# Streaming weights and indices from DRAM, and moving three pieces of work between GpSimd, VectorE and the DMA queue

### What does this kernel compute?

```python
# layer 0, per image
off = einsum('nchw,oc->nohw', gn(x), w_grid) + b_grid          # 9 taps, 2 coordinates
out = conv3x3_stride3(bilinear(gn(x), base + tap + off), w_conv)
x   = x + out
# layer 1, per image
y  = silu(groupnorm(conv3x3(gn(x))))
h  = layernorm(y);  xm, z = split(h @ in_proj);  xm = silu(depthwise3x3(xm))
for k in range(4):                                             # four directions, L = 16384 steps
    dt = softplus(dt_w[k] @ dts + dt_b[k])
    hst = hst * exp(dt * A[k]) + (dt * u) * B[k]               # 128 channels x 16 states
    out_y[k] = sum_n(hst * C[k]) + D[k] * u
y2 = layernorm(sum_k(out_y[k])) * silu(z)
x  = x + (y + y2 @ out_proj) + y
```

### Which lines change?

The weights and indices of the next image are stored to DRAM at the end of `stage_norm_and_positions`, and a row of each is loaded per chunk by SP in `stage_scans`, in place of the copies by ScalarE (`take_weights`) and VectorE (`indices`). `dt_u` goes from GpSimd to VectorE, one pair behind `finish_dt`. GpSimd's nine gathers of a row, one ahead of each product and one at the end, are issued as three groups of three ahead of the products of pairs 1, 4 and 7. In layer 1 the residual's load goes to the convolution stage, its arithmetic to VectorE at the end of each turn of the layernorm stage, and its store follows each turn.

```diff
@@ -195,12 +195,14 @@
 
-def stage_norm_and_positions(nc, io, keep, img, wts, idx):
+def stage_norm_and_positions(nc, io, keep, img, wts, idx, spill=False):
+
...
     PAR = H * 2 * TAPS
+    STEPS_OF_INDEX, STEPS_OF_ALL = 16, 21
     with ExitStack() as ctx:
@@ -218,7 +220,7 @@
         names = ("x_loaded", "cst_loaded", "pad_ready", "norm_ready", "group_ready", "rows_ready", "pos_ready",
-                 "base_ready", "steps", "table_stored") + STAT_SEMS
+                 "base_ready", "steps", "table_stored", "plan_stored") + STAT_SEMS
         with phase(nc, *names) as (block, sems):
@@ -241,6 +243,12 @@
                                 .then_inc(s["table_stored"], 16)
+                if spill:
+                    sp.wait_ge(s["steps"], STEPS_OF_INDEX)
+                    sp.dma_start(io["irows"], idx[:, 0:H * TAPS]).then_inc(s["plan_stored"], 16)
+                    sp.wait_ge(s["steps"], STEPS_OF_ALL)
+                    sp.dma_start(io["wrows"], wts[:, :]).then_inc(s["plan_stored"], 16)
+                    sp.wait_ge(s["plan_stored"], 32)
                 sp.wait_ge(s["table_stored"], 16 * 8)
@@ -456,7 +464,8 @@
 
-def stage_conv_groupnorm(nc, io, keep, img, y):
+def stage_conv_groupnorm(nc, io, keep, img, y, base):
+
@@ -513,7 +522,7 @@
 
-        names = ("cst_loaded", "conv_ready", "y_ready", "aff_ready", "out_ready") + STAT_SEMS
+        names = ("cst_loaded", "conv_ready", "y_ready", "aff_ready", "out_ready", "base_loaded") + STAT_SEMS
         with phase(nc, *names) as (block, sems):
@@ -521,6 +530,10 @@
                     sp.dma_start(dst[:, :], src).then_inc(s["cst_loaded"], 16)
+                for half in range(2):
+                    sp.dma_start(base[half * C:(half + 1) * C, :], io["x1"][img][:, half * HALF:(half + 1) * HALF])\
+                        .then_inc(s["base_loaded"], 16)
+                sp.wait_ge(s["base_loaded"], 32)
 
@@ -582,14 +595,9 @@
         names = ("cst_loaded", "mean_ready", "dev_ready", "sq_ready", "var_ready", "ln_ready", "rstd_ready",
-                 "h_ready", "proj_ready", "xm_ready", "hs_ready", "pad_ready", "x1_loaded0", "x1_loaded1",
-                 "y_added", "base_stored")
+                 "h_ready", "proj_ready", "xm_ready", "hs_ready", "pad_ready", "y_added", "base_stored")
         with phase(nc, *names) as (block, sems):
             s = dict(zip(names, sems))
-            x1_loaded = sems[12:14]
-            PART = HALF // 2
-            part = lambda a, q: a[:, q * PART:(q + 1) * PART]
-            in_dram = lambda a, q: a.rearrange("c (s f) -> s c f", s=2)[:, :, q * PART:(q + 1) * PART]
             SLOTS = range(Q)
@@ -598,22 +606,20 @@
                     sp.dma_start(dst[:, :], src).then_inc(s["cst_loaded"], 16)
-                for q in range(2):
-                    sp.dma_start(part(base, q), in_dram(io["x1"][img], q)).then_inc(x1_loaded[q], 16)
-                for q in range(2):
-                    sp.wait_ge(s["y_added"], 2 * q + 2)
-                    sp.dma_start(in_dram(io["basebuf"], q), part(base, q)).then_inc(s["base_stored"], 16)
-                sp.wait_ge(s["base_stored"], 32)
+
+                @turns(sp, TURNS)
+                def _(i):
+                    after(sp, s["y_added"], Q * (i + 1))
+                    for half in range(2):
+                        sp.dma_start(io["basebuf"][:, bass.ds(Q * i * N + half * HALF, Q * N)],
+                                     base[half * C:(half + 1) * C, bass.ds(Q * i * N, Q * N)])\
+                            .then_inc(s["base_stored"], 16)
+                sp.wait_ge(s["base_stored"], 16 * 2 * TURNS)
 
...
                     pool.memset(edge, 0.0).then_inc(s["pad_ready"], 1)
-                for q in range(2):
-                    pool.wait_ge(x1_loaded[q], 16)
-                    pool.tensor_tensor(part(base, q), part(base, q), part(y, q), ALU.add).then_inc(s["y_added"], 1)
-                    pool.wait_ge(s["y_added"], 2 * q + 1)
-                    pool.tensor_tensor(part(base, q), part(base, q), part(y, q), ALU.add).then_inc(s["y_added"], 1)
 
@@ -688,6 +694,10 @@
                                           ALU.mult, ALU.add).then_inc(s["h_ready"], 1)
+                    for q in SLOTS:
+                        dve.scalar_tensor_tensor(out=base[:, chunk(i, q)], in0=y[:, chunk(i, q)], scalar=2.0,
+                                                 in1=base[:, chunk(i, q)], op0=ALU.mult, op1=ALU.add)\
+                            .then_inc(s["y_added"], 1)
 
@@ -844,7 +854,7 @@
 
-def stage_scans(nc, io, keep, xm, nxt=None, img=0, wts=None, idx=None):
+def stage_scans(nc, io, keep, xm, nxt=None, img=0):
 
@@ -887,7 +897,7 @@
             + tuple(f"c_loaded{p}" for p in range(PAIRS)) \
-            + ("wc_loaded", "now_ready", "wrow_ready", "weighted", "turned", "samples_ready", "conv_steps", "row_ready",
+            + ("wc_loaded", "now_loaded0", "now_loaded1", "wrow_loaded0", "wrow_loaded1", "weighted", "turned", "samples_ready", "conv_steps", "row_ready",
                "xin_loaded0", "xin_loaded1", "row_stored0", "row_stored1")
@@ -902,6 +912,10 @@
+
+            def of_row_apart(eng, x, third):
+                after_apart(eng, gathered[x.slot * THIRDS + third], 16 * PART * (img * (DIR * LCH // 2) + x.half),
+                            s["passed"])
 
@@ -967,11 +981,27 @@
 
+                def load_indices(x):
+                    if x.ahead(-2).there:
+                        for third in range(THIRDS):
+                            of_row_apart(sp, x.ahead(-2), third)
+                    sp.dma_start(now[:, x.slot, :], io["irows"][:, x.row(TAPS)])\
+                        .then_inc(s[f"now_loaded{x.slot}"], 16)
+
+                def load_weights(x):
+                    apart(sp, "weighted", THIRDS * (x.g - 1))
+                    sp.dma_start(wrow[:, x.slot, :], io["wrows"][:, x.row(4 * TAPS)])\
+                        .then_inc(s[f"wrow_loaded{x.slot}"], 16)
+
...
                     for p in range(PAIRS):
+                        if p == 2 and fills:
+                            load_weights(x)
+                        if p == 3 and fills and x.ahead(-1).there and coming.there:
+                            load_indices(coming)
                         if p == 4 and fills and x.ahead(-2).there:
@@ -984,6 +1014,8 @@
                 if fills:
+                    load_indices(Chunk(0, 0, 0))
+                    load_indices(Chunk(0, 0, 1))
                     sp.dma_start(wc[:, :], io["wc"]).then_inc(s["wc_loaded"], 16)
@@ -1194,17 +1226,13 @@
 
-                def take_weights(x):
-                    wait(act, "weighted", THIRDS * (x.g - 1))
-                    act.activation(wrow[:, x.slot, :], wts[:, x.row(4 * TAPS)], ACT.Copy).then_inc(s["wrow_ready"], 1)
-
...
                         if n == 0:
-                            wait(act, "wrow_ready", x.g + 1)
+                            wait(act, f"wrow_loaded{x.slot}", 16 * x.half)
                         if n % (4 * PART) == 0:
@@ -1223,8 +1251,6 @@
                         weigh(one, 4 * p if p < 6 else 24 + 6 * (p - 6), 4 * p + 4 if p < 6 else 30 + 6 * (p - 6))
-                    if p == 7:
-                        take_weights(x)
                     if p == 1 and two.there:
@@ -1274,6 +1300,11 @@
 
+                def dt_u(x):
+                    apart(dve, "dt_ready", x.g + 1)
+                    dve.tensor_tensor(as_view(dtu[:, x.slot, :], x), as_view(dt[:, x.slot, :], x), view(xm, x),
+                                      ALU.mult).then_inc(s["dtu_ready"], 1)
+
@@ -1302,12 +1333,6 @@
-
-                def indices(x):
-                    if x.ahead(-2).there:
-                        for third in range(THIRDS):
-                            of_row(dve, x.ahead(-2), third)
-                    dve.tensor_copy(now[:, x.slot, :], idx[:, x.row(TAPS)]).then_inc(s["now_ready"], 1)
 
@@ -1328,16 +1353,14 @@
                             finish_dt(coming)
+                        if coming.there and p == 6:
+                            dt_u(coming)
                         if fills and p == 3:
...
                                 add_x(x.ahead(-2))
-                            if x.ahead(-1).there and coming.there:
-                                indices(coming)
-
-                if fills:
-                    indices(Chunk(0, 0, 0))
-                    indices(Chunk(0, 0, 1))
+
                 finish_dt(Chunk(0, 0, 0))
+                dt_u(Chunk(0, 0, 0))
                 mul_b(Chunk(0, 0, 0), 0)
@@ -1347,15 +1370,10 @@
             def _(pool):
-                def dt_u(x):
-                    apart(pool, "dt_ready", x.g + 1)
-                    pool.tensor_tensor(as_view(dtu[:, x.slot, :], x), as_view(dt[:, x.slot, :], x), view(xm, x),
-                                       ALU.mult).then_inc(s["dtu_ready"], 1)
-
...
                     if tap == 0:
-                        apart(pool, "now_ready", x.g + 1)
+                        apart(pool, f"now_loaded{x.slot}", 16 * x.half)
```

(26 more changed lines are left out.)

### What did one profiled run look like?

One profiled execution on the slowest core, in us unless ns is written; L12 is line 12 of the kernel. 1 busy time (PEld: TensorE's weight loads), 2 busy tenths in 40 slices (PEclk: granted clock), 3 DMA queues, 4 the chain that ended last, 5 costly groups with the idle time before them and its releaser, 6 DMA issues. The chain is left out here.

```text
span 39916.0 us, 598931 instructions
## 1 busy us (share of the span) xinstructions
PE 26718.3 (67%) x136872; PEld 17863.1 (45%) x136872; DVE 34977.6 (88%) x32448; ACT 26172.3 (66%) x63618; POOL 31005.5 (78%) x18804
## 2 busy tenths in 40 slices
PE   4467765677657766577665776667766677656666
PEld 3335553445534554254543555435553455534443
DVE  2289996999969999599996999869997899969999
ACT  0058884688837788387873888648885588845554
POOL 6659994799938999299983999749995599946776
PEclk7788887888878888788887888888888788878777
DMA  3245653555535555355553555535554455534444
GB/s 108 81 147 188 193 193 119 169 190 193 194 100 187 190 194 194 102 184 192 193 182 111 185 192 194 172 120 187 193 193 141 149 188 193 193 118 148 164 164 158
DMA packets 2804971, 6642.75 MB, mean 166 GB/s; under 512 B 386139, under 2 KB 1164861, under 8 KB 2798149
## 3 DMA queue, kind: packets, MB, share of 16 engines
q1 hardware_dynamic: 2361924, 5426.55, 41.5%
q0 software_dynamic: 442368, 1208.55, 9.9%
HBM read 6028.43 MB, written 605.16 MB: 166 GB/s over the span
## 5 line engine op out<-in xcount | busy, mean ns | idle before, releaser
L1374 POOL TENSOR_TENSOR f_hc<-f_hs,f_hc 128x1024 f32<-128x1024 f32 x8192 | 19472.9, 2377 | 1206.3 <-DVE f_hs L1286 1070.0
L1286 DVE TENSOR_TENSOR_SCAN f_hs<-f_da,f_hs,f_pb 128x512 f32<-128x512 f32 x15872 | 19636.4, 1265 | 0.0
L1187 ACT ACTIVATE f_da<-f_dt,aneg 128x512 f32<-128x512 f32 x16384 | 10923.1, 714 | 5663.0 <-DVE f_hs L1286 5627.2
L1046 PE MATMUL f_pb<-f_parts,sel 96*128 96x512 bf16 x16384 | 6804.3, 434 | 8976.3 <-DVE f_hs L1286 8965.9
L1057 PE MATMUL f_py<-ident,f_hc 128*128 128x128 f32 x65536 | 9971.8, 303 | 214.1 <-DVE f_ybuf L1293 172.5
L1303 DVE TENSOR_TENSOR f_pb<-f_pb,f_dtu 128x1024 f32<-128x1024 f32 x8192 | 9909.3, 1210 | 169.9 <-POOL f_dtu L1352 102.7
L1057 PEld LDWEIGHTS f_py<-ident,f_hc 128*128 128x128 f32 x65536 | 8933.9, 158 | 1347.2 <-issue 915.9
L1361 POOL DMA_INDIRECT f_g<-table,f_now x8064 | 8154.5, 1011 | 1405.8 <-issue 1281.2
L1210 ACT ACTIVATE f_g<-f_g,f_wrow 128x64 f32<-128x64 f32 x32256 | 8381.9, 334 | 0.0
L1046 PEld LDWEIGHTS f_pb<-f_parts,sel 96*128 96x128 bf16 x16384 | 1560.6, 101 | 12886.5 <-DVE f_hs L1286 12456.2
L1083 PE MATMUL f_pcv<-f_smp,f_wc 128*64 128x128 f32 x16128 | 3084.4, 343 | 16.9 <-ACT f_smp L1218 16.9
(11 more groups left out here) (155 smaller groups left out, 20459.3 us busy)
## 6 DMA issues: line engine op xcount, KB each, us to landing
f_hc<-crows SPq DMA_DIRECT2D x8192, 512.0 KB, 3.5
ysum<-f_ybuf SPq DMA_DIRECT2D x1024, 256.0 KB, 4.6
f_ybuf<-ysum SPq DMA_DIRECT2D x768, 256.0 KB, 4.4
f_g<-table,f_now POOLq DMA_INDIRECT x8064
table<-a_rows SPq DMA_DIRECT2D x32, 2112.0 KB, 15.4
gatebuf<-e_gate SPq DMA_DIRECT2D x256, 256.0 KB, 2.1
g_sm<-ysum SPq DMA_DIRECT2D x256, 256.0 KB, 3.0
g_gate<-gatebuf SPq DMA_DIRECT2D x256, 256.0 KB, 5.0
```

The source lines that it names most:

```text
L1046: last = pe.matmul(pb[:, 2 * (p % 2) + j, :], sel[:, n:n + 1].to_broadcast([96, P]), parts[:, x.slot, :], start=True, stop=True)
L1187: act.activation(da[:, n % 4, :], dt[:, x.slot, :], ACT.Exp, scale=keep["aneg"][:, x.k * DST + n:x.k * DST + n + 1])\
L1286: dve.tensor_tensor_scan(turn(hs[:, n, :], x), turn(da[:, at, :], x), turn(pb[:, at, :], x), 0.0 if begins else hs[:, n, last_col:last_col ...
L1374: pool.tensor_tensor(hc[:, p, :], hs[:, 2 * p:2 * p + 2, :].rearrange("p a b -> p (a b)"), hc[:, p, :], ALU.mult).then_inc(s["hc_ready"], 1)
```

### What were the times without the change?

| | |
|---|---|
| median of 3 runs | 39879.76 us (39875.57 to 39884.44) |
| profiled execution | 39917.78 us, span 39916.0 us |
| granted TensorE clock, mean | 0.84 |
| busy: PE / DVE / ACT / POOL | 67% / 88% / 66% / 78% |
| L1286 DVE, scans | 15872 of 1265 ns, and 512 of 1202 ns without a carried state |
| L1303 DVE, multiplication by B | 8192 of 1210 ns |
| L1374 POOL, multiplication by C | 8192 of 2377 ns |
| L1361 POOL, indirect DMA | 8064 of 1011 ns |
| L1352 POOL, dt*u | 1024 of 1415 ns |
| L1310 DVE, copy of nine indices | 896 of about 1900 ns |
| L1275 DVE, sum that makes dt | 1024 of 691 ns |
| L614 and L616 POOL, residual | 16 each of 8.9 and 9.0 us |
| one chunk with a fill | 31.04 us (from the sum of y at 20009.77 us to the next at 20040.81 us) |

### Faster or slower?

New time over old: 1.0588, so slower.

The changed kernel takes 42228.03 us (median of 4 runs, 42198.74 to 42236.46) against 39879.74 us before: ratio 1.0588, 95% interval 1.0569 to 1.0606. It is slower by 2348 us.

What follows compares the result with a forecast made beforehand. GpSimd was taken to set the pace in scans of images 0 to 6, VectorE in the last image's. 39880 + 90 + 80 - 545 + 90 = 39,595 us, range 38,900 to 40,250; faster 0.66, same 0.1, slower 0.24.

Steps and rivals of the forecast that it cites:

- GpSimd's products and some operations of VectorE exclude each other: Scans of images 0 to 6: VectorE's copy of nine indices, 1.85 us, waits for GpSimd's product, tying both engines' pace.
- GpSimd sets the length of a chunk: Scans with gathers: losing dt*u 1.29 us, bunching 0.70 and held-up product 0.65 give 31.1 us, about +90 us over 896 chunks.
- The strongest way to slower: Scans: three gathers delay a product, so dt or dt*u on VectorE waits 1 to 2 us; 40,490 us at 1.0 per chunk.
- dt*u takes about 0.69 us on VectorE: Scans: dt*u on VectorE takes about as long as the sum making dt; last image's 128 chunks +0.6 us each, +80.
- the layernorm stage of image 0 ends near 2080 us: Layernorm stage: earlier residual load and a store per turn save 68 us each of eight times, -545 us.
- storing weights and indices to DRAM costs 13 us per image: Position stage waits for a 2.4 MB store, estimated at 13 us (8 to 22), seven times: +90 us.

### Why was the prediction wrong?

The main cause of the slower time: with the gathers in groups of three, two of GpSimd's products (the multiplications by C) run back to back (4.68 us) when VectorE's sum that makes dt is due, and this sum, with both operands in SBUF, waits for both. It takes 4673 ns in the scans of image 0, where it took 691. That is +509.6 us per image; the copy of the indices that is gone takes 243.3 off again, dt*u on VectorE adds 118.0, and the stage grew by 409.6 us. With the gathers apart again, and nothing else changed, the kernel took 38819.83 us; with the groups kept but one operand of the sum read from PSUM (and its bias left out), 39514.36 us; with all of the change, 42228.03 us. In the kernel before, the groups alone, with none of the rest, took it from 39879.97 to 41175.14 us (one run); there the copy of the indices did the waiting.

Step by step:

- That GpSimd's products and some operations of VectorE exclude each other, which ties the two engines to one pace: right. The copy of nine indices ended with the product beside it, and the same kind of wait decided the outcome. The Trainium skill, SBUF — State Buffer, section Who interferes with whom, says that a VectorE instruction with two SBUF inputs contends with a GpSimd instruction that reads SBUF, and that one with at most one SBUF input, outside the two-port modes, doesn't. This case agrees: 4.66 us for the sum beside products with both operands in SBUF, 0.65 us with one in PSUM. The copy reads one operand in SBUF and waited too (1.90 us on the mean, 0.16 us at the start of an image, with no product beside it); which mode it ran in, no row shows.
- That GpSimd sets the length of a chunk, at 31.04 - 1.29 + 0.70 + 0.65 = 31.1 us: this is the step that failed. GpSimd's own terms were fair: its idle time ahead of the gathers grew by 0.76 us a chunk in image 0 (182.8 to 279.7 us), forecast as 0.70, and a product that dt*u holds up took 2.73 us where 2.37 is usual (3.14 at most in column directions), forecast as 0.65 more. But the sum priced only how long VectorE would hold GpSimd up. It put at nothing how long GpSimd would hold up VectorE's sum that makes dt, and left that at its old 0.69 us. VectorE became the limit: its sum of dt waits about 4.0 us per chunk, GpSimd's products then wait for scans (6098.9 us in the run, 1070.0 before), and the chunk is 34.66 us on the mean of image 0, where 31.46 were measured before. That is +2867 us over seven images at the rate of image 0 (2845 from the rows of each), forecast as +90.
- The strongest way to slower that was named, a product made late by the gathers that dt or dt*u meets on VectorE, at 1 to 2 us (40,490 us at 1.0): the right mechanism, too small, and kept out of the main sum. It was priced as a wait for one running product; 4.0 us were measured. In the kernel before, the sum met one running product too, 0.12 us before its end, and a gather came next. A group of 3.5 us in front of a product, in a chunk where pairs are 3.5 us apart, makes the next product due before the late one ends, so that there is no gap between the two, and the waiting operation got in only behind the second.
- That dt*u takes about 0.69 us on VectorE: 0.66 us in row directions, 1.03 in column directions, where it reads `xm` with a stride, and 0.91 on the mean of the run, some waits included; +109 us in the last image (128 x 0.85), forecast as +80.
- That the layernorm stage of image 0 ends near 2080 us, -545 us over eight images: it ended at 2064.69 us, 84.1 us shorter, -673 us in all. The term was mis-sized: with a store of the residual after each turn hardly anything is left behind the last turn (the last store is issued by 2057.93 us).
- That storing weights and indices to DRAM costs 13 us per image, +90 us: 7.6 us, +53 us.

With 34.66 us a chunk put in place of the forecast one the sum gives 39880 + 2867 + 109 - 673 + 53 = 42236 us, within 8 us of the measured time. That it is so near is partly chance: with the stages of all images in their own lengths the same sum gives 42218 us.

### What carries over to other kernels?

Before work of GpSimd is grouped or reordered, list VectorE's operations that read two SBUF operands (or copy within SBUF), and look in the timeline at what GpSimd does when each is due: in a gap, or beside a gather with no product close behind it, they took their own length; in a run of products they took the rest of the whole run (4.66 us for 0.65 us of work). Gaps between GpSimd's products can be worth more than the issue time that grouping changes: here consecutive gathers even lie further apart (0.30 us) than a gather and the product ahead of it (0.16 us). Where such an operation can't be placed in a gap, reading one of its operands from PSUM spared it the wait (0.65 us in the same place).

### What was unexpected of the hardware?

- A VectorE operation that waits for GpSimd wasn't let in between two products that follow each other without a gap: the sum waited out 4.68 us of two products, and so did all 861 sums of the run that had two products beside them. Of these, 66 were due in the last 0.42 us of a gather, ahead of both products, and waited for both all the same. One of them in the changed kernel, VectorE and then GpSimd:

```profile
18403.54 5.63 DVE L1301 TENSOR_TENSOR f_dt<-f_relu,f_soft 128x512 f32<-128x512 f32 x1
```

```profile
18402.97 0.95 POOL L1379 DMA_INDIRECT f_g<-table,f_now  x1 [0.30 <-issue]
18403.94 4.67 POOL L1392 TENSOR_TENSOR f_hc<-f_hs,f_hc 128x1024 f32<-128x1024 f32 x2
```

With the gathers apart, sums due as late as 0.2 us before a product ran in their own time and the product was stretched to 2.73 us, so the distance alone doesn't decide. In the layernorm stage of the kernel before, where GpSimd adds the residual in two operations of 8.9 us and the second depends on the first and starts 0.08 us behind it, no VectorE operation took longer than 9.29 us, so one got in there. What decides at the hand-over wasn't tried.
- Gathers that start with such an operation, or just behind its start, are stretched: with the gathers apart, 1.40 us for the one that starts at 20011.73, 0.11 us into the sum of dt, and 1.53 us for the one that starts with dt*u at 20015.69, where 0.98 to 0.99 is usual. A gather that was already running when the sum started kept its length: with the second group one pair later, 0.98 us for the one at 20016.82, with the sum at 20017.62. The Trainium skill, SBUF — State Buffer, section Who interferes with whom, has the two-input operation contend with GpSimd's reads of SBUF and not with an instruction that only writes, and infers that descriptor generation needs the write side. These gathers were held up all the same; they also read their indices (`f_now`) from SBUF, and whether it is that read that is held up was not tried.
